# More identity products between TensorE's jobs: 124 in 23 places, where there were 52 in eight

### What is the reference?

```python
h = concat([cls, patches @ W + b, txt])            # 274 x 192 per image
x = layernorm(h)
q, k, v = heads(x @ Wq + bq), heads(x @ Wk + bk), heads(x @ Wv + bv)   # 12 heads of 16
scores = q @ k.T / sqrt(16)
u = v_ = 0
for _ in range(3):
    u  = log_mu - logsumexp(scores + v_, axis=-1)  # rows
    v_ = log_mu - logsumexp(scores + u, axis=-2)   # columns
ctx = (exp(scores + u + v_) * 274) @ v
h = h + layernorm_g(ctx @ Wo + bo + x)
out = h + gelu(layernorm(h) @ W0 + b0) @ W1 + b1   # hidden width 768, weights masked by alphas
```

### What was edited?

Six of the places with identity products get more of them, and fifteen new places get some, from image 1 to the last one. In all 72 products are added: 14 in the old places, 58 in the new ones, of which 25 stand between the second-last image's ffn_down and the last image's turn_h2. Nothing else is changed: no job is moved, and no bank of a job. The bank named is mostly that of the job that follows.

```diff
             embed(0, 1, 1)
-            spare(13, 2)
+            spare(16, 2)
             turn_hn(0, 0, 2)
...
-            spare(8, 4)
+            spare(11, 4)
             turn_hn(1, 0, 4)
-            spare(5, 6)
+            spare(7, 6)
             scores(0, FIRST, 0, 6, 0, 7)
...
-            spare(13, 0)
+            spare(16, 0)
             turn_logs("L", 0, 0, 0)
-            spare(6, 6)
+            spare(8, 6)
             scores(1, FIRST, 0, 6, 3, 4)
-            spare(3, 5)
+            spare(4, 5)
             scores(0, COLUMNS, 0, 5, 7, 1, 0, 2, 6, 3, 4, 5)
...
+            spare(5, 6)
             turn_logs("M", 1, 1, 6)
             scores(2, FIRST, 8, 3)
             embed(4, 1, 5)
+            spare(4, 1)
             scores(1, PLAN, 0, 1, 7, 6, 4)
...
+            spare(2, 2)
             scores(2, PLAN, 0, 2, 1, 6, 4, 3)
...
+            spare(4, 3)
             turn_logs("M", 5, 1, 3)
...
             ffn_down(3, 1, 0)
+            spare(2, 2)
             scores(5, PLAN, 0, 2, 3, 6, 5)
...
             scores(7, FIRST, 6, 4)
+            spare(1, 1)
             out_proj(5, 0, 1)
...
             context(6, 1, 3)
+            spare(2, 4)
             out_proj(6, 0, 4)
             out_proj(6, 1, 1)
             out_proj(6, 2, 6)
+            spare(1, 7)
             turn_logs("M", 7, 1, 7)
             ffn_down(5, 1, 3)
+            spare(5, 0)
             scores(7, PLAN, 0, 0, 2, 5, 4, 7, 1, 6, 3, 0, 2)
...
+            spare(1, 7)
             turn_h2(6, 0, 7)
...
             ffn_up(6, 0, 2)
+            spare(1, 4)
             h4(7, 2)
...
             t5(7, 6)
+            spare(1, 2)
             h6(7, 0, 2)
...
             context(7, 1, 5)
+            spare(2, 3)
             out_proj(7, 0, 3)
             out_proj(7, 1, 2)
             out_proj(7, 2, 0)
             ffn_down(6, 1, 7)
+            spare(25, 1)
             turn_h2(7, 0, 1)
             turn_h2(7, 1, 4)
             ffn_down(6, 2, 6)
...
             ffn_up(7, 5, 4)
+            spare(2, 7)
             ffn_down(7, 1, 7)
```

### Where does the old version spend its time?

One profiled execution on the slowest core, in us unless ns is written; L12 is line 12 of the kernel. 1 busy time (PEld: TensorE's weight loads), 2 busy tenths in 40 slices (PEclk: granted clock), 3 DMA queues, 4 the chain that ended last, 5 costly groups with the idle time before them and its releaser, 6 DMA issues.

```text
span 518.5 us, 13817 instructions; the slowest of 8 cores (510.2 to 518.5 us)
## 1 busy us (share of the span) xinstructions
PE 472.3 (91%) x4948; PEld 312.9 (60%) x4948; DVE 360.0 (69%) x1262; ACT 369.3 (71%) x1463; POOL 130.4 (25%) x208
## 2 busy tenths in 40 slices
PE   7799798997999999999999999988998999799966
PEld 7687655454657675667566666564755365446655
DVE  5449867678976998599948976798588656730430
ACT  1109688766888869887988798977997898575011
POOL 4347426972620222202500230006000100010020
PEclk9889959899999999999999999998999799989968
DMA  7653210230122002310420012201120001000000
GB/s 159 163 141 73 70 39 9 70 106 13 54 61 73 8 9 72 107 30 3 112 72 28 2 34 67 58 17 53 34 58 3 19 3 34 3 18 23 12 18 18
DMA packets 34142, 25.22 MB, mean 49 GB/s; under 512 B 6481, under 2 KB 32346, under 8 KB 34074
## 3 DMA queue, kind: packets, MB, share of 16 engines
q1 hardware_dynamic: 31786, 22.84, 16.2%
q10 hardware_dynamic: 2288, 1.50, 1.3%
HBM read 10.57 MB, written 2.81 MB: 26 GB/s over the span
## 4 chain that ended last, share of the span: by engine, by line
PE 49%; DVE 18%; ACT 12%; SPq 8%; DMA 6%; issue 4%; POOL 1%; ACTq 1%; DVEq 0%; POOLq 0%
PE bank L368 9%; PE bank L509 7%; PE bank L348 6%; SPq L306 5%; PE bank L381 5%; ACT G L1626 5%; ACT PL L1626 4%; PE bank L464 4%; PE bank L531 4%; PE bank L544 3%; DMA h_sb<-in_txt 3%; PE bank L561 2%; DVE neg_r L2001 2%; DVE neg_c L2001 2%; PE bank L486 2%
## 5 line engine op out<-in xcount | busy, mean ns | idle before, releaser
L1626 ACT ACTIVATE bank<-bank,neg_r 128x274 f32<-128x274 f32 x216 | 101.1, 477 | 29.3 <-DVE neg_r L2001 28.4
L1626 ACT ACTIVATE G<-bank,neg_c 128x274 f32<-128x274 f32 x216 | 103.0, 510 | 9.2 <-DVE neg_c L2001 7.3
L2001 DVE TENSOR_REDUCE neg_c<-bank 128x1 f32<-128x274 f32 x216 | 82.1, 431 | 20.3 <-PE bank L348 19.3
L2001 DVE TENSOR_REDUCE neg_r<-bank 128x1 f32<-128x274 f32 x216 | 84.7, 431 | 14.4 <-PE bank L348 13.5
L1626 ACT ACTIVATE PL<-bank 128x274 f32<-128x274 f32 x216 | 83.5, 444 | 13.0 <-PE bank L348 13.0
L348 PE MATMUL bank<-k_stack,q_stack 96*128 96x274 bf16 (+1 forms) x384 | 80.1, 290 | 6.5 <-DMA k_stack<-log_rest 2.4
L1482 POOL TENSOR_TENSOR rstd_b<-mv_b,minus_half 128x3 f32<-128x3 f32 x8 | 7.2, 898 | 215.2 <-DVE mv_b L2152 215.2
L348 PEld LDWEIGHTS bank<-k_stack,q_stack 96*128 96x128 bf16 (+1 forms) x384 | 31.5, 98 | 38.6 <-ACT PL L1626 11.0
L1626 ACT ACTIVATION_READ_ACCUMULATOR PL<-bank 128x1 f32 x216 | 54.6, 253 | 0.0
L1626 ACT ACTIVATION_READ_ACCUMULATOR G<-bank,neg_c 128x1 f32 x216 | 48.7, 226 | 0.0
L1626 ACT ACTIVATION_READ_ACCUMULATOR bank<-bank,neg_r 128x1 f32 x216 | 47.5, 220 | 0.0
(11 more groups left out here) (186 smaller groups left out, 932.9 us busy)
## 6 DMA issues: line engine op xcount, KB each, us to landing
x_sb<-in_x SPq DMA_DIRECT2D x7, 588.0 KB, 4.6
q_stack<-qk_parts SPq DMA_DIRECT2D x48, 72.0 KB, 2.7
k_stack<-qk_parts SPq DMA_DIRECT2D x42, 72.0 KB, 2.7
a_spread<-a_rows_dram SPq DMA_DIRECT2D x32, 68.5 KB
q_stack<-qk_parts SPq DMA_DIRECT2D x48, 36.0 KB, 2.0
out_tokens<-out_sb SPq DMA_DIRECT2D x8, 192.0 KB
k_stack<-qk_parts SPq DMA_DIRECT2D x42, 36.0 KB, 2.1
a_rows_dram<-a_row SPq DMA_DIRECT2D x8, 137.0 KB, 2.2
```

The costliest lines, as they stand in the source:

```text
L1626: nc.scalar.activation(dst, bank[:, 0:S], ACT.Exp, accum_out=total[:, col:col + 1], **bias).then_inc(freed(job, image), 1)
L2001: nc.vector.tensor_reduce((neg_r, neg_c)[phase][:, col:col + 1], tile[:, 0:S], op=ALU.max, axis=AX_X, negate=True).then_inc(max_ready[phas ...
```

### What were the times without the change?

| what | value |
|---|---|
| median of three runs | 522.19 us |
| profiled execution, its own time | 520.28 us |
| its span, slowest core (others from 510.2) | 518.5 us |
| TensorE matmul busy | 472.3 us, 91% |
| VectorE busy | 360.0 us, 69% |
| ScalarE busy | 369.3 us, 71% |
| mean granted TensorE clock of the eight cores | 0.945 to 0.967 |
| TensorE's longest idle times by what ended them | 5.4 us (y_sb), 3.5 us (hn_sb), 2.4 us (log_parts) |

### What happened to the run time?

Change in run time: -0.53%.

The kernel got 0.5% faster: 518.4 us against 522.15 us, medians of 20 runs each. The ratio is 0.9947, with a 95% interval of 0.9928 to 0.9967, so some 2.8 us were gained (1.7 to 3.8) where 6.2 were forecast. In some executions the cores of one die run at a lower clock and the time is longer; the medians include them, the ratios leave them out.

What follows compares the result with a forecast made beforehand. The prediction took TensorE to bound the steady state and a chain to bound the tail. From 522.2 us it took 3.2 for the tail and 6 for the denser order, and added 3 exposed: 516 us, range 510.5 to 522.

Steps and rivals of the forecast that it cites:

- The main cause: In the tail, 25 products filling the 5.38 us idle ahead of the last image's turn keep the granted clock from dropping.
- The tail's size: From the last image's turn through its down projection: 3.2 us gained on every core, net of overrun and waits.
- The fill: 25 products ahead of the last image's turn take 5.8 us and end some 0.3 us after the tokens come.
- The rest of the order: Outside the tail: the other 47 products, 10.8 us, expose 3 us while the denser order gives back 6 us.
- The rival: Drops outside the tail stay, only moved, while the 47 products delay a full TensorE by 7 of 10.8 us: 526 us.

### Why was the prediction half right?

**The main cause, right.** The prediction said that filling the idle time ahead of the last image's turn would keep the clock up behind it. The kernel is 2.8 us faster because TensorE's clock no longer falls in the tail. Before, TensorE stood idle for 5.38 us ahead of the last image's turn of tokens and then ran the turn and, on the slowest core, most of the up projection at a granted clock of 0.50, the 1.2 GHz level. The 25 products fill that time and the granted clock is 1.00. From the turn to the last down projections it took 10.3 us in the mean of eight cores before and 7.8 after. With these 25 products alone the kernel was 0.54% faster (ratio 0.9946, 0.991 to 0.9982), as much as with all 72; with the 47 others alone it stood still (1.0001, 0.997 to 1.0032). With 12 products in the same place, which left 2.71 us idle, the clock fell all the same and nothing was gained (1.0029), so it is the clock that counts and not the products. The Trainium skill, "TensorE: Matmul & The Clock Gate", section "What's actually happening", says that "the default state is throttled, and activity releases the throttle". The trace agrees: 0.50 behind the idle time, 1.00 where it was filled.

**The tail's size, somewhat off.** The prediction put 3.2 us on every core, read off the slowest one. That core gained 4.0 us there (11.84 to 7.81), the mean core 2.4 (10.27 to 7.84): on the others the stretch had been 9.6 to 10.5 us. How much a drop costs varies between cores and executions. In two other kernels that leave the gap empty the mean core took 10.2 and 11.1 us, so the clock in the tail is worth 2.3 to 3.2 us. One term was added up wrong: six columns of the up projection at 0.86 us are 5.2 us, not 5.0; on the chain with the clock held they took 4.85, against 7.92 before.

**The fill, close.** It was said that 25 products take 5.8 us and come out 0.3 us after the tokens. They took 5.58 us, and the turn started 0.04 us later behind out_proj than before (9.86 us against 9.82).

**The rest of the order, wrong, and this is the step that failed.** The prediction let the other 47 products give back 6 us of clock and cost 3. By the traces 1.5 us of clock came back outside the tail, and no time did. Up to the last down projections the mean core had lost 21.5 us of clock before and 16.2 after, 5.3 less, and 3.8 of that is in the last two stretches. (The 26 us that the prediction started from are the slowest core's.) The largest drop stayed: between the first and second turns of log rows, near 55 to 76 us, 5.7 us of clock were lost before and 6.3 after. What keeps it there is open. The 6 us were counted from a page of the profile that shows that clock is lost. It doesn't show that an idle gap which the change fills is what loses it, nor that it costs time. Between the fourth and the fifth turn of log rows it cost none: before, five cores lost 1.6 to 1.7 us of clock there and took 27.6 us, and so did two cores that lost none; after, seven of eight lost none and took 27.6 to 27.7 us. One place did answer. Between the last turn of log rows and the last out_proj, 10 added products (2.2 us of work) cost nothing, and with the 47 alone the stretch went from 39.1 to 38.5 us. But the stretch from the first to the second turn grew by 0.7 us, with 0.7 us of products added in it. Net: nothing that the runs can tell from zero, where a gain of 3 us had been put.

**The rival.** The prediction's strongest way to no gain had 7 of the 10.8 us of added work exposed and the drops unmoved, which would have made 526 us. The drops did mostly stay, but the products cost less. With the 47 alone the interval ends at 1.7 us slower, and 1.9 us of clock came back ahead of the last out_proj. If all of that clock had been time, the 47 would have cost 3.6 us at most, an estimate from these two numbers. So most of them stand in idle time, and the 3 us put for them can be neither confirmed nor refuted.

### What carries over to other kernels?

Filling TensorE's idle time pays where real TensorE work on the critical path follows at half clock, and here only when the fill reached up to that work: 12 products gained nothing, 25 gained 0.5%, and 40 gave it all back at 0.22 us each. Count the gain of such a fill by the stretch behind the gap, on every core and not only the slowest, and give no credit for lost clock elsewhere until a gap in front of it has been found that the change fills to its end, and a core without the drop has been seen to take less time there.

### What did the runs show of the hardware?

A gap filled in part can be worth no more than one left empty. With 5.38 us idle, 0.6 us of clock were lost in the mean before the last turn, where TensorE had nothing to do, and 3.2 behind it. With 2.71 us idle none was lost before it, and 3.4 behind it on all eight cores. The stretch behind the turn was then 10.7 us; in the three kernels that leave the gap empty it was 10.2, 10.3 and 11.1, so it isn't shown that the part fill is worse.

A drop of the clock costs nearly its full price in one place and nothing in another. Between the twelfth and the thirteenth turn of log rows the kernel before took 27.6 us on the six cores that lost no clock, and 29.1 and 29.3 on the two that lost 1.7 us. Between the fourth and the fifth it took 27.6 us on five cores that lost 1.6 to 1.7 us and on two that lost none. What decides which core gets a drop stays open; no run here was made for it.
